# Where TensorE makes the last output tile of a mixer: ahead of, or behind, the second scores of an attention step

### What is the reference?

```python
# the mixer: 16 heads of 64, 512 tokens per sequence
scores = where(causal_mask, -inf, einsum('bqhd,bkhd->bhqk', q, k))
attn = softmax(scores, axis=-2)
z = einsum('bhqk,bkhd->bqhd', attn, v)          # -> (tokens, 1024)
s = z @ W_o.T + b_o                             # the mixer's output

# the gate branch: for l in 0, 1
q, k, v = split(shift_token(x) @ wqkv)          # 8 heads of 64
q, k = rotary_xpos(l2norm(q) * qs, l2norm(k) * ks)
o = local_attention(q, k, v)                    # windows of 64 and the one before
x = x + o @ wo
x = x + ffn(layernorm(shift_token(x)))

x = x0 + s * silu(gate)
```

### What does the change do?

TensorE's list in step 0 of layer 2 is changed, and nothing else: mixer tile 2 stays where it was; tile 3, the last, is made behind unit 1 of the mixer's scores, ahead of the values of local tile 2 (the third). The signal `f_out_done` that `take_mixer` waits for comes with tile 3, as before.

```diff
@@ attentions, TensorE's list @@
             if i + 2 < TT and (l or i + 2):
                 queries_keys(e, m, z, l, i + 2)
             if i == 0 and l:
-                mixer_output(e, m, f, l - 1, range(2, NT))
+                mixer_output(e, m, f, l - 1, range(2, NT - 1))
             if i == TT - 1:
...
             if p is not None:
                 f_scores(p, 1)
                 if p % NHP:
                     pair_values(e, m, f, p - 1, LAST_KEYS)
+            if i == 0 and l:
+                mixer_output(e, m, f, l - 1, range(NT - 1, NT))
             if 0 <= i - 1 < TT:
                 turn_weights(i - 1)
...
             if i + 2 < TT and (l or i + 2):
                 values(e, m, z, i + 2)
```

### What does the profiler show before the change?

One profiled execution on the slowest core, in us unless ns is written; L12 is line 12 of the kernel. 1 busy time (PEld: TensorE's weight loads), 2 busy tenths in 40 slices (PEclk: granted clock), 3 DMA queues, 4 the chain that ended last, 5 costly groups with the idle time before them and its releaser, 6 DMA issues.

```text
span 572.9 us, 12552 instructions; the slowest of 8 cores (566.9 to 572.9 us)
## 1 busy us (share of the span) xinstructions
PE 519.5 (91%) x4856; PEld 419.0 (73%) x4880; DVE 466.0 (81%) x866; ACT 353.1 (62%) x838; POOL 230.6 (40%) x159
## 2 busy tenths in 40 slices
PE   7979799999968987699999989889899999989796
PEld 7869799999956675366776656668766767666686
DVE  5999999999999787988888966568888888866353
ACT  3837676767542555577777666657387678746342
POOL 1015376342252645546554420426554455501111
PEclk8979899999997998899999999999999999989899
DMA  6992100000002000000000002000100000000001
GB/s 193 211 304 96 46 21 1 2 1 2 2 1 84 12 1 9 20 20 20 20 20 20 2 20 84 2 0 12 28 10 20 20 21 20 20 2 1 1 1 37
DMA packets 13404, 20.18 MB, mean 35 GB/s; under 512 B 3097, under 2 KB 8610, under 8 KB 13346
## 3 DMA queue, kind: packets, MB, share of 16 engines
q1 hardware_dynamic: 13346, 19.38, 12.3%
HBM read 13.81 MB, written 0.52 MB: 25 GB/s over the span
## 4 chain that ended last, share of the span: by engine, by line
PE 41%; DVE 13%; ACT 8%; issue 6%; POOL 1%; ACTq 0%; DVEq 0%; POOLq 0%
PE bank L1345 6%; PE bank L1076 6%; PE bank L740 4%; ACT early L1508 4%; PE bank L1774 3%; PE bank L1375 2%; PE bank L1348 2%; PE bank L732 2%; PE bank L1417 2%; PE bank L1331 2%; DVE nmax L1652 2%; PE bank L1394 2%; PE bank L1362 1%; PE bank L1782 1%; PE bank L1094 1%
## 5 line engine op out<-in xcount | busy, mean ns | idle before, releaser
L1508 ACT ACTIVATE early<-bank,nmax 128x512 f32<-128x512 f32 (+3 forms) x128 | 66.2, 525 | 79.6 <-PE bank L1076 40.0
L624 PE MATMUL bank<-w,turned 128*128 128x128 f32 x576 | 73.6, 283 | 3.1 <-issue 3.1
L624 PEld LDWEIGHTS bank<-w,turned 128*128 128x128 f32 x576 | 70.6, 199 | 4.2 <-issue 3.2
L1652 DVE TENSOR_REDUCE nmax<-bank 128x2 f32<-128x1024 f32 (+1 forms) x64 | 51.2, 821 | 26.4 <-PE bank L1348 26.2
L472 ACT ACTIVATE turned<-bank,b 128x256 f32<-128x256 f32 x144 | 56.6, 480 | 22.0 <-PE bank L611 22.0
L765 POOL TENSOR_TENSOR work<-work,sint 128x512 f32<-128x512 f32 x28 | 37.2, 1344 | 74.6 <-ACT work L750 74.6
L113 POOL TENSOR_TENSOR nrm<-nrm,minus_half 128x16 f32<-128x16 f32 x16 | 58.9, 3684 | 4.5 <-DVE nrm L774 3.2
L565 POOL TENSOR_TENSOR acc<-acc,ys 128x256 f32<-128x256 f32 x32 | 26.9, 841 | 59.8 <-ACT ys L482 59.6
L1605 POOL TENSOR_TENSOR early<-v,rsum 128x512 f32<-128x512 f32 x16 | 27.2, 1701 | 54.5 <-DVE rsum L1659 54.5
L611 PE MATMUL bank<-xH,w1H 128*128 128x256 f32 x144 | 43.7, 304 | 0.0
L1076 PE MATMUL bank<-early 128*64 128x512 f32 (+3 forms) x256 | 41.5, 445 | 0.4 <-DVE kL L106 0.4
(11 more groups left out here) (290 smaller groups left out, 1470.0 us busy)
## 6 DMA issues: line engine op xcount, KB each, us to landing
v2s<-v SPq DMA_DIRECT2D x30, 130.0 KB, 2.3
w_raw<-in_w SPq DMA_DIRECT2D x3, 768.0 KB, 10.2
w<-in_w SPq DMA_DIRECT2D x3, 768.0 KB, 7.9
early<-early SPq DMA_DIRECT2D x8, 128.0 KB, 3.1
wqkv_raw<-in_wqkv SPq DMA_DIRECT2D x1, 768.0 KB, 5.5
turned<-in_wqkv SPq DMA_DIRECT2D x1, 768.0 KB, 4.8
x<-in_x SPq DMA_DIRECT2D x2, 256.0 KB, 4.0
woT<-in_woT SPq DMA_DIRECT2D x1, 512.0 KB, 9.4
```

What stands on the lines that cost most here:

```text
L624: ins = e.matmul(m["bank"][:, 4 + i % 2, n * P:(n + 1) * P], m["hact"][:, i % 2, f, n * P:(n + 1) * P], m["w2"][:, x, f, :], start=(f == 0 ...
L1508: ins = e.activation(m["p1"][:, h, KOFF[k]:KOFF[k] + KLEN[k]], m["bank"][:, FS + h, AT[k]:AT[k] + KLEN[k]], ACT.Exp, bias=m["nmax"][:, p % ...
L1652: ins = e.tensor_reduce(m["nmax"][:, p % 2, k, :], m["bank"][:, FS:FS + 2, AT[k]:AT[k] + KLEN[k]], AX.X, ALU.max, negate=True)
```

### How long did it take before?

| what | value |
|---|---|
| time, median of 3 runs | 575.43 us (573.46 to 575.92) |
| the profiled execution: time, span of its slowest core | 574.72 us, 572.9 us (core 2) |
| spans of cores 0 to 7, us | 568.3, 568.5, 572.9, 572.3, 570.5, 572.8, 572.5, 566.9 |
| mean granted TensorE clock, cores 0 to 7 | 0.976, 0.976, 0.967, 0.964, 0.970, 0.962, 0.963, 0.976 |
| busy on core 2: TensorE, VectorE, ScalarE, GpSimd | 91%, 81%, 62%, 40% |
| the chain that ended last on core 2, by engine | TensorE 41%, VectorE 13%, ScalarE 8%, issue 6% |

### Did it help?

Run time stayed within half a per cent, down by 0.32%.

The kernel with the change takes 573.57 us (median of 22 runs), the kernel before, run beside it, 575.11 us (22 runs). The ratio is 0.9968, with a 95% interval from 0.9959 to 0.9977, or 1.8 us less. In some runs two or more cores of a die ran at a lower clock, whatever the kernel; ratios leave out such runs, means per core such dies, and counts of cores such cores.

A forecast was written before the change was run, and what follows sets the result against it. TensorE, VectorE and ScalarE take turns on the mixer's scores, and VectorE's in-order list sets what remains. No work is removed; 0.3 to 0.5 us reaches the end, clock counted as nothing: 575.0 us, from 572.6 to 577.0.

The forecast's parts named there:

- the 0.5% that was given 0.87: Whole kernel: time within 0.5% of before, chance 0.87; faster by over 0.5% had 0.07, slower 0.06.
- the gain under 0.1%: End of the kernel: the 0.3 to 0.5 us expected to reach the next step and the end, under 0.1%.
- the second unit of scores was held up by the mixer's tiles: TensorE, unit 1 of the mixer's scores: held up 1.1 us by the mixer, would start about 408.7 instead of 409.75.
- the third unit would start 0.9 us earlier on TensorE: TensorE, unit 2 of the scores: would start at 412.2, behind tile 3 and the values, instead of 413.08.
- VectorE's list in order would eat most of it: VectorE: the addition waits for tile 3, about 411.35 instead of 411.67; maxima of unit 2 gain only 0.3 us.
- 0.3 to 0.5 us were to reach the next step: Handover to the next step, where engines have no slack: 0.3 to 0.5 us earlier.
- a shorter idle stretch might spare some cores a fall of the clock: TensorE ahead of unit 2: might spare some cores a loss like core 3's 0.72; counted as nothing.
- the clock might drop on the slowest core by the two shorter waits: TensorE's two shorter waits: part of the strongest way to slower, 577.5 us; slower had chance 0.06.

### Why was the prediction right on the chain and wrong on what the change is worth?

The main cause of the measured 1.8 us (ratio 0.9968, 0.9959 to 0.9977) is TensorE's granted clock. Before, TensorE stood idle for 1.56 us ahead of the third unit of scores, and behind that idle time the clock fell to half on 9 of 16 cores in two profiles; with the last mixer tile in that place it fell on none of 8. Six extra products that nobody reads, put into the idle time of the kernel before with nothing else moved, took the time to 0.9953 of before (0.9929 to 0.9977), and three of them, which leave 0.90 us idle, to 0.9955 (0.9930 to 0.9979). Neither shortens the chain of work, as the next step still begins 16.3 us behind this one, before and with the products; both keep the clock. What the change shortens in the chain is 0.16 us: from VectorE's first maxima in this step to those of the next it is 16.17 instead of 16.33 us on a core without a fall.

The time of 573.57 us lies within the range that was forecast, 572.6 to 577.0 us, and the gain within the 0.5% that was given 0.87. That is no proof of the working: the forecast had the gain under 0.1%, all of it from the chain, and the measured 0.3% came for the most part from the one effect that it put at nothing. That the time came out is in part luck.

Point by point:

- That the second unit of scores was held up by the mixer's tiles and would start 1.1 us earlier: right, 1.07 us on TensorE and on its maxima.
- That the third unit would start 0.9 us earlier on TensorE: right, 0.92 us.
- That VectorE's list in order would eat most of it, since the mixer's addition waits for the last tile: right in kind, too generous in size. The addition was put 0.3 us earlier and came 0.11 us earlier, because one tile made alone took 2.0 us and not the 1.8 us taken as half of the 3.73 us of two tiles in a row. 0.3 to 0.5 us were to reach the next step; 0.16 us did.
- That a shorter idle stretch might spare some cores a fall of the clock, but that nothing was to be counted for it, as cores without that fall ended as late: this is the step that failed. It was argued from one profile, in which 3 of 8 cores had the fall and the two cores that ended as late without it had other falls of the clock, at 509 and 533 us (the slowest) and at 533 us. A second profile of the same kernel had it on 6 of 8. In that execution a core with the fall reached the next step 1.5 us later than one without (17.81 against 16.29 us), and the six cores that had it ended at 571.8 to 573.1 us, the two without at 569.0 and 569.6 us; five of the six had a later fall in it as well.
- That the clock might drop on the slowest core by the two shorter waits: it did not; 0.63 us ahead of the second unit and 0.79 us ahead of the next projection left the clock at full speed on all 8 cores of the profile.

The sum, as an estimate from these counts: 9 of 16 cores times 1.2 to 1.5 us is 0.7 to 0.8 us per core, less than the 1.4 and 2.1 us (each with a standard error of 0.3) that six and three extra products gave in the mean span. Another part lies in the falls from 505 to 537 us: the 16 cores of before had 9 of them (on 8 cores), the 22 of the kernel after and the two filled ones 5 (on 3 cores), and from the next step to the end a core needs 147.9 us without one and 149.4 us with one. At 1.5 us each that is about 0.5 us per core more, 1.2 to 1.3 us in all; what is left of the 2.1 us is not explained. The two kernels in which the chain changed fit the count as well. With the last tile made behind the values of the third local tile no core had the first fall (0.7 to 0.8 us gained), four of eight had a later one, as before, and the step grew by 0.78 us: its mean span, 571.05 us, is that of before. With the last tile left out, which shortens the step by 1.06 us, 1.33 us of idle time and the fall on 5 of 8 cores came back, and the mean span fell by 1.3 us.

A later fall belongs to code that no edit touched, and why there were fewer stays open. In the second profile of before, five of the six cores with the first fall had the later one and neither of the two without it; but in the first profile it was one of three with and two of five without, with the last tile left out one of five with and two of three without. Whether the first brings on the second, or the moment at which the stage begins does, was not tried.

The clock's part in this is what the Trainium skill describes on its page "TensorE: Matmul & The Clock Gate", section "What's actually happening": the array's clock is gated by how busy it has been of late, and it runs either at 2.4 GHz or at half of that. The trace agrees: in the second profile of before, 0.50 was granted from 413 to 415 us on a core with the fall and 1.00 in the same window on one without. The same page's section "A second HAM failure mode: psum-queue depth-cycling" tells of short, frequent idle times between groups of matmuls, as PSUM banks are used in turn, that make the clock swing. This kernel is a relative of that case and not the same: one wait of 1.56 us, for two score banks to be read, was followed by one fall.

### What carries over to other kernels?

When TensorE waits for another engine (here 1.56 us), look at the granted clock of every core behind that wait, in more than one profile, before calling the wait free; here the fall behind it cost 1.2 to 1.5 us on a core that it struck, nearly as long as the wait itself. Work that is due anyway is the best filling, and the place of an operation may be worth more for what it fills than for what it unblocks. To tell the two apart, fill the gap with products that nobody reads, and leave the order alone.

### What did the runs show of the hardware?

- Behind an idle time of 1.56 us the clock fell on some cores and not on others in the same execution (in one profile 6 of 8, core 1 and core 7 spared), though all eight ran the same instructions; behind 1.33 us in the same place (the last tile left out) on 5 of 8, and with 0.90 us left idle there on none of 8.
- Length alone does not decide: an idle time of 1.49 us ahead of the next projection, with the last tile made behind the values, was followed by no fall on any of 8 cores.
- While the clock was at half, one 128x256 product started every 0.21 us instead of every 0.12 us; the durations in the rows, 415 ns instead of 282 ns, overlap and understate it.
- One fall cost a core of the kernel before 1.2 to 1.5 us in the step, and a later one 1.5 us (149.4 instead of 147.9 us from the next step to the end).
